# Turning layer 1's attention probabilities: 64-row transposes in pairs, one PSUM bank for the lower queries and one for the upper

## The chip, the cores and the metric

The kernel runs on one core of a Trainium2 chip. The metric is device time in microseconds (us) of one execution; the median of several executions counts. Engines are named as in the profile: PE (TensorE matmul), PEld (TensorE weight load), DVE (VectorE), ACT (ScalarE), POOL (GpSimd), SP (SyncE, which issues transfers).

## The reference, cut to what matters

The whole is a two-layer decoder. In each layer stand a self-attention, a second attention or routed experts, and a feed-forward part, with a layer norm behind each. The change touches one of these alone, the attention of layer 1: 4 sequences of 256 tokens, width 256, 32 query heads that share 8 key heads of 64 columns, a window of 128 positions to either side, and one more logit per head (the sink) that takes part in the softmax and is then dropped:

```
scores = jnp.einsum('bquh,bkuh->buqk', q, k)
scores = jnp.where(sw_mask[None, None, :, :], scores, NEG)
combined = jnp.concatenate([scores, sink_logits], axis=-1)
probs = jax.nn.softmax(combined.astype(jnp.float32), axis=-1)
attn = probs[..., :-1].astype(hidden_states.dtype)
out = jnp.einsum('buqk,bkuh->bquh', attn, v)
return jnp.einsum('bquh,uhm->bqm', out, Wo) + bo
```

All of it is fp32.

## The kernel before

`attention_1` first projects queries, keys and values, then works through 64 slots. A slot `t` is two query heads of one key head and one sequence; two slots make a group `g = t // 2`, which has its own buffer for the turned probabilities and its own output bank. Every engine has its program for all slots written out in order, and they are held together by semaphores alone.

What a slot goes through, with the lines of the kernel before:

- **score(t)** (L1123, PE): four fp32 matmuls, which the trace shows as eight rows, since each runs as two. Each uses 64 of the array's rows: head `u = 0` rows 0 to 63, head `u = 1` rows 64 to 127, and the two go to different PSUM banks (`psS`, two buffers of two banks).
- **peak(t)** (L1265, DVE): for each head and half of the queries (four blocks of 128 queries by 256 keys) it adds the mask, takes the maximum with the sink and copies the scores to `Sm`.
- **exps(t)** (L1428, ACT): the exponential of the four blocks into `Pr`, with the sum in `den`.
- **reverse(t)** (L1273, DVE): the reciprocal of the four sums. It waits for all four exponentials.
- **norm(t)** (L1470, POOL): the product of `Pr` and the reciprocals.
- **turn(t)** (L1138, PE): eight transposes of 128 queries by 128 keys, out of `Pr`, into two PSUM banks: `psT[:, 0]` takes the head `u = 0`, `psT[:, 1]` the head `u = 1`. There is one such pair of banks, so the turn of a head waits until its bank has been copied out.
- **keep(t)**: ACT copies the bank of `u = 0` (L1437), DVE that of `u = 1` (L1280), into `PT`, 512 columns each.
- **mix(g, kt)** (L1151, PE): the values times the turned probabilities, for half of the keys; two of these make a group, so each slot's turn of the loop has one.
- **store(g)** (L1284, DVE): the group's output out of PSUM, every second slot.

In PE's loop the order for a running `t` is score(t+1), turn(t-2), mix. DVE's is reverse(t-1), peak(t), keep(t-2) and, for even `t`, store. ACT's is exps(t), keep(t-2). So DVE's first step of a round waits for the exponentials of the round before, and ACT's first exponential waits for DVE's first block of the same round. Behind the last slots PE interleaves the first output projections (L1166) with the last turns.

Of the kernel before, what the change touches and what calls it, by code (L numbers as in the profile page):

```python
# [4 lines left out]

F32 = mybir.dt.float32
F32R = mybir.dt.float32r
# [3 lines left out]
ACT = mybir.ActivationFunctionType  # L11
# [3 lines left out]
P = 128  # L15
# [8 lines left out]
NC, CINTER = 16, 128  # L24
TOPK = 4
Q = P // 4
NTILE = (TOPK * NT * P + NE * (Q - 1)) // P + 1
NQ = 4 * NTILE
NSORT = (NT * P + B * (P - 1)) // P
# [8 lines left out]
def need(eng, sem, value):  # L38

    if not (isinstance(value, int) and value <= 0):  # L40
        eng.wait_ge(sem, value)
# [912 lines left out]
def attention_1(nc, c, X, one, in_place, W1, BQK, bqk, BV, bv, SK, NSK, WO1, wo1, BO1, TOK, QT, KT, V, order, unsorted, stored, W_in, w_in, loads):  # L954
# [4 lines left out]
    with ExitStack() as stack:  # L959
# [6 lines left out]
        Pr = one[:, 2056:6168].rearrange("p (i n k) -> p i n k", i=4, n=4)  # L966
        PT = one[:, 6168:10264].rearrange("p (g n) -> p g n", g=2)
# [21 lines left out]
        ps = st.ps("a1_ps", [P, 3, 2, 512])  # L989
        ends_ps = st.ps("a1_psO", [P, 2, 512])  # L990
        psX = ends_ps[:, 0, :].rearrange("p (k s) -> p k s", k=KD)
        psT = ps[:, 1].rearrange("p u (k s) -> p u k s", k=2)
        psR, psN, psP = ps[:, 1, 0, :], ps[:, 1, 1, :], ends_ps[:, 0, :]
        xT = st.sem("p1_xT")
        xk = st.sem("p1_xk")
# [14 lines left out]
        flipped = st.sem("a1_flipped")  # L1010
        copied_a = st.sem("a1_copied_a")
        copied_v = st.sem("a1_copied_v")
        mixed = st.sem("a1_mixed")
        kept = st.sem("a1_kept")
        s = {n: st.sem("o1_" + n) for n in ("made", "taken", "own", "ranked", "owned", "located", "placed",
                                           "numbered", "rowed", "ordered")}
# [31 lines left out]
        def arrived(eng, *which):  # L1048
            for i in which:
                eng.wait_ge(moved_e[i % 3], landed(i))  # L1050
                eng.wait_ge(moved_o[i % 3], landed(i))
# [7 lines left out]
        def psY(t):  # L1059
            return ps[:, 2 if t % 4 < 2 else 0, t % 2, 0:D]  # L1060

        def turned_to(g, n):

            halves = PT[:, g % 2, :].rearrange("p (h k j q) -> p h k j q", h=2, k=2, j=2)
            return halves[:, n % 2, :, n // 2, :]

        def sinks(t, n, count):
            head = (t // 2 // B) * 4 + 2 * (t % 2) + n
# [6 lines left out]
        @block.sync  # L1075
        def _(sp):
            sp.dma_start(BQK[:], bqk).then_inc(loads["bias1"], 16)
            sp.dma_start(BV, bv.to_broadcast([P, NKV1])).then_inc(loads["bias1"], 16)
            move(sp, 0, moved_e)
            sp.wait_ge(v_made, NT)  # L1080
            sp.dma_start(WO1, wo1.rearrange("(v p) o -> p v o", p=P)).then_inc(loads["wo1"], 16)
            sp.wait_ge(mixed, GROUPS)
            sp.dma_start(W_in, w_in).then_inc(loads["w_in"], 16)
            for t in range(0, NT, 2):
                keep_rows(sp, t)

        @block.tensor
        def _(pe):
# [38 lines left out]
            def turn(t):  # L1127
                pe.wait_ge(normed, t + 1)
                if t == 0:
                    pe.wait_ge(turned, LAST)  # L1130
                for u in range(2):
                    if u == 0:
                        need(pe, copied_a, t)
                    else:
                        need(pe, copied_v, t)
                    for qt in range(2):
                        for kt in range(2):
                            last = nc.tensor.transpose(psT[:, u, kt, qt * P:(qt + 1) * P],  # L1138
                                                       Pr[:, t % 4, 2 * u + qt, kt * P:(kt + 1) * P], c["ident"])
                    last.then_inc(flipped, 1)  # L1140

            def mix(g, kt):
                if kt == 0:
# [53 lines left out]
            for i, (n, g) in enumerate(jobs):  # L1197
# [4 lines left out]
                for e in range(2):  # L1202
                    for k in range(KD):
                        last = nc.tensor.matmul(ps[:, i % 3, e, :], W1[:, k, (2 * g + e) * P:(2 * g + e + 1) * P],  # L1204
                                                XT[:, k, n * 512:(n + 1) * 512],
                                                start=(k == 0), stop=(k == KD - 1))
# [32 lines left out]
        def _(dve):  # L1239
# [35 lines left out]
            def keep(t):  # L1275
                dve.wait_ge(flipped, 2 * t + 2)
                if t == 0:
                    arrived(dve, LAST - 3, LAST - 2, LAST - 1)
                need(dve, mixed, t // 2 - 1)
                nc.vector.tensor_copy(turned_to(t // 2, 2 * (t % 2) + 1), psT[:, 1, :, :]).then_inc(copied_v, 1)  # L1280

            def store(g):
                dve.wait_ge(mixed, g + 1)
# [132 lines left out]
        @block.scalar  # L1416
        def _(act):
            def exps(t):
                need(act, flipped, 2 * (t - 3))
                need(act, recip, t - 1)  # L1420
                act.wait_ge(sunk, sum(1 for n in new_sinks if n <= t))
                if t == 0:
                    act.wait_ge(roped, 2 * LAST)
                if t == 1:
                    arrived(act, LAST - 3, LAST - 2, LAST - 1)
                for n in range(4):
                    act.wait_ge(maxed, 4 * t + n + 1)
                    nc.scalar.activation(Pr[:, t % 4, n, :], Sm[:, t % 2, n, :], ACT.Exp, bias=nm[:, t % 2, n:n + 1],  # L1428
                                         scale=-1.0, accum_out=den[:, t % 2, n:n + 1]).then_inc(expd, 1)

            def keep(t):
                act.wait_ge(flipped, 2 * t + 1)
                if t == 0:
                    act.wait_ge(v_made, NT)
                    act.wait_ge(v_kept, NT)
                need(act, mixed, t // 2 - 1)
                nc.scalar.activation(turned_to(t // 2, 2 * (t % 2)), psT[:, 0, :, :],  # L1437
                                     ACT.Copy).then_inc(copied_a, 1)

            for r in range(4):  # L1440
                act.wait_ge(xT, r + 1)
                nc.scalar.activation(XT[:, :, 2 * r * P:(2 * r + 2) * P], psX[:, :, :], ACT.Copy).then_inc(xk, 1)
            nc.scalar.activation(warm[:, 0:1], c["ones"][:, 0:1], ACT.Exp)
            move(act, 1, moved_o)
            for t in range(SLOTS + LT):
                if t < SLOTS:
                    exps(t)
                if 0 <= t - LT < SLOTS:
                    keep(t - LT)
            nc.scalar.activation(warm[:, 1:2], c["ones"][:, 0:1], ACT.Sqrt)  # L1450
            for t in range(NT):
                act.wait_ge(ln.has_var, t + 1)
                nc.scalar.activation(ln.std[:, t:t + 1], ln.mv[:, t, 1:2], ACT.Sqrt,
                                     bias=c["eps"][:, 0:1]).then_inc(ln.has_std, 1)
                if t > 0 and t % 2 == 0:
                    keep_rows(act, t - 1)
            keep_rows(act, NT - 1)
# [272 lines left out]
def route(nc, c, tiles):  # L1730
# [5 lines left out]
    with ExitStack() as stack:  # L1736
# [16 lines left out]
        place = st.sb("ro_place", [P, PAIRS])  # L1753
        in_tile = st.sb("ro_in_tile", [P, PAIRS, NTILE], F32R)
        in_place = st.sb("ro_in_place", [P, PAIRS, P], F32R)
        number = st.sb("ro_number", [P, NTILE])
        empty = st.sb("ro_empty", [P, NTILE])
        over = st.sb("ro_over", [NQ // 2, 2, NE])
# [10 lines left out]
        def _(pe):  # L1769
# [23 lines left out]
            for i in range(PAIRS):  # L1793
                if i % NT == 0:
                    pe.wait_ge(s["numbered"], i // NT + 1)
                    pe.wait_ge(s["placed"], i // NT + 1)
                last = nc.tensor.matmul(psP[:, 0:NTILE], in_place[:, i, :], in_tile[:, i, :],
                                        start=(i == 0), stop=(i == PAIRS - 1))
# [17 lines left out]
        def _(dve):  # L1816
# [13 lines left out]

            link(nc.vector.tensor_scalar(full[:, :], psN[:, 0:NE], 1.0 / Q, (Q - 1) / (2.0 * Q), ALU.mult,
                                         ALU.add))
# [9 lines left out]
            link(nc.vector.tensor_tensor(first[:, :], end, full[:, :], ALU.subtract))  # L1842
            link(nc.vector.tensor_scalar(first[:, :], first[:, :], float(Q), None, ALU.mult))
            link(nc.vector.tensor_tensor(slot[:, :, :], psR[:, 0:NT * NE].rearrange("p (t e) -> p t e", t=NT),
# [17 lines left out]
            for k in range(TOPK):  # L1862
                which = slice(k * NT, (k + 1) * NT)
                for out, width, of, done in ((in_tile, NTILE, tile, "located"), (in_place, P, place, "placed")):
                    nc.vector.tensor_tensor(out[:, which, :],
# [72 lines left out]
def experts(nc, c, X, CT, tiles, W, rows, in_rows, pairs, out, loads):  # L1938
# [4 lines left out]
    with ExitStack() as stack:  # L1943
# [96 lines left out]
        def _(pe):  # L2040
            held, owners = {}, {}
            spin(nc, c, psD[:, 1], 5)
            for k in range(NTILE + 3):
# [10 lines left out]
                if j is not None:  # L2054
# [7 lines left out]
                    for kk in range(KD):  # L2062
                        for q in range(4):
                            mine = slice(q * Q, (q + 1) * Q)
                            w = (W.w_in[:, bass.ds(e * KD + kk, 1), :].rearrange("p a n -> p (a n)") if q == 0
# [4 lines left out]
                    for kk in range(KD):  # L2070
                        for q in range(4):
                            mine = slice(q * Q, (q + 1) * Q)
                            w = (W.c_in[:, bass.ds(ch * KD + kk, 1), :].rearrange("p a n -> p (a n)") if q == 0
# [14 lines left out]
                if j is not None:  # L2088
# [8 lines left out]
                    for q in range(4):  # L2097
                        mine = slice(q * Q, (q + 1) * Q)
                        w = (W.w_out[0:INTER, bass.ds(e, 1), :].rearrange("p a n -> p (a n)") if q == 0
# [362 lines left out]
```

## Time and profile before

| | |
|---|---|
| median of 3 runs | 850.3 us (850.22 to 851.81) |
| span of the profiled execution | 853.1 us |
| busy share of the span: PE, PEld | 90%, 57% |
| busy share: DVE, ACT, POOL | 72%, 54%, 50% |
| the slots of layer 1's attention | about 341 to 535 us of the span |

The profiled execution's own time is its span, first to last instruction, 853.1 us; it is 2.8 us above the median of the runs. A busy engine is not always one that sets the pace: matmul rows overlap, and a row that begins may still wait for its weights. So the stage is best read from the starts of the steps, slot by slot: the step from one start to the next is what an engine really spends.

### The profile page before, as it was taken

How to read it: one execution, taken by the hardware profiler on the slowest of the kernel's cores; microseconds unless marked ns; L12 is line 12 of the kernel's file. 1: busy time of each engine (PE TensorE's matmuls, PEld its weight loads, DVE VectorE, ACT ScalarE, POOL GpSimd, SP SyncE). 2: the span in 40 equal slices, each digit the busy share in tenths (PEclk: the TensorE clock that was granted, in tenths of full speed). 3: DMA queues.
4: the chain of work that ended last, by engine and by line, in shares of the span. 5: the costliest groups of instructions: out<-in, count | busy, mean ns of one | idle time of the engine just before them, and what ended most of it. 6: DMA issues, size and time to landing. Idle time of an engine off the chain costs nothing. (4 is left out here: it accounts for less than half of the span.)

```text
span 853.1 us, 18300 instructions
## 1 busy us (share of the span) xinstructions
PE 770.9 (90%) x5840; PEld 487.7 (57%) x5840; DVE 612.0 (72%) x2058; ACT 462.9 (54%) x1485; POOL 425.0 (50%) x424
## 2 busy tenths in 40 slices
PE   6999989897969999999999999999796699999944
PEld 3766666665844444555555555788575555555523
DVE  1667787796776777888888888342355678888856
ACT  2477887574431000888888888200233387776734
POOL 4355565562004566656666665100640178888840
PEclk9999999999979999999999999999896599999976
DMA  9500000000003666300000000150268422222225
GB/s 324 190 2 2 2 2 1 2 2 1 1 13 98 168 167 161 99 2 1 2 2 1 2 1 1 70 245 25 77 246 218 140 63 80 73 79 72 74 72 182
DMA packets 32237, 63.17 MB, mean 74 GB/s; under 512 B 6592, under 2 KB 21068, under 8 KB 31280
## 3 DMA queue, kind: packets, MB, share of 16 engines
q1 hardware_dynamic: 20704, 41.40, 15.1%
q0 software_dynamic: 4896, 11.95, 4.5%
q10 hardware_dynamic: 6544, 8.67, 3.8%
q8 instruction: 48, 0.79, 0.4%
q14 instruction: 45, 0.37, 0.1%
HBM read 41.01 MB, written 9.84 MB: 60 GB/s over the span
## 5 line engine op out<-in xcount | busy, mean ns | idle before, releaser
L1428 ACT ACTIVATE a_room<-a_room,a_nm 128x257 f32<-128x257 f32 x256 | 127.2, 499 | 100.7 <-DVE a_nm L1265 99.9
L1470 POOL TENSOR_TENSOR a_room<-a_room,a_rd 128x1024 f32<-128x1024 f32 x64 | 121.2, 1893 | 65.9 <-DVE a_rd L1273 65.5
L1265 DVE CUSTOM_DVE_ANT_0 a_room<-a_ps,table,NSK 128x256 f32<-128x256 f32 x256 | 107.8, 477 | 0.4 <-PE a_ps L1123 0.4
L836 ACT ACTIVATE l_Pr<-l_Sm,l_nm 128x128 f32<-128x128 f32 (+1 forms) x192 | 88.3, 461 | 33.0 <-DVE l_nm L656 18.9
L922 POOL TENSOR_TENSOR l_Pr<-l_Pr,l_rd 128x256 f32<-128x256 f32 (+1 forms) x80 | 81.9, 1041 | 46.8 <-DVE l_rd L670 46.6
L1123 PEld LDWEIGHTS a_ps<-room 64*128 64x128 f32 x512 | 44.1, 186 | 53.2 <-issue 48.5
L1123 PE MATMUL a_ps<-room 64*128 64x256 f32 x512 | 72.3, 402 | 0.5 <-DVE a_nm L1265 0.5
L1245 DVE SCALAR_TENSOR_TENSOR a_room<-a_ps,BQK,table 128x512 f32<-128x512 f32 x80 | 56.4, 746 | 20.5 <-PE a_ps L1204 20.5
L1138 PE MATMUL a_ps<-table,a_room 128*128 128x128 f32 x512 | 69.7, 279 | 1.1 <-ACT a_room L1437 1.1
L1204 PE MATMUL a_ps<-a_room,W 128*128 128x512 f32 x160 | 69.6, 592 | 0.0
L1151 PE MATMUL a_psO<-a_room,room 128*64 128x512 f32 x256 | 68.8, 617 | 0.0
L1138 PEld LDWEIGHTS a_ps<-table,a_room 128*128 128x128 f32 x512 | 55.0, 141 | 22.4 <-issue 21.9
L1476 POOL TENSOR_TENSOR a_room<-a_room 128x512 f32<-128x512 f32 x20 | 25.4, 1270 | 75.8 <-DVE a_room L1245 75.8
L2134 ACT ACTIVATE ex_w_in<-room 128x384 f32 x120 | 53.7, 515 | 12.1 <-issue 12.1
L1280 DVE COPY a_room<-a_ps 128x512 f32<-128x512 f32 x64 | 44.2, 691 | 20.7 <-PE a_ps L1138 14.8
L1166 PE MATMUL a_ps<-W,room 128*128 128x256 f32 x256 | 56.8, 381 | 0.0
L1166 PEld LDWEIGHTS a_ps<-W,room 128*128 128x128 f32 x256 | 48.2, 190 | 9.6 <-issue 3.2
L2182 DVE COPY ex_c_in<-room 128x512 f32 x120 | 48.7, 459 | 5.7 <-issue 5.7
L678 DVE COPY l_PT<-l_psT 128x384 f32<-128x384 f32 (+1 forms) x48 | 28.7, 598 | 33.1 <-PE l_psT L476 32.7
L2011 POOL DMA_INDIRECT pairs<-ex_y,ti_index x40 | 42.3, 1057 | 19.6 <-issue 10.9
L1204 PEld LDWEIGHTS a_ps<-a_room,W 128*128 128x128 f32 x160 | 30.2, 190 | 37.0 <-issue 36.8
L1428 ACT ACTIVATION_READ_ACCUMULATOR a_room<-a_room,a_nm 128x1 f32 x256 | 47.8, 187 | 0.0
(333 smaller groups left out, 1790.3 us busy)
## 6 DMA issues: line engine op xcount, KB each, us to landing
room<-a_room SPq DMA_DIRECT2D x96, 64.0 KB, 2.1
room<-a_room ACTq DMA_DIRECT2D x96, 64.0 KB, 2.1
room<-in_w_in SPq DMA_DIRECT2D x1, 6144.0 KB, 18.3
room<-in_c_in SPq DMA_DIRECT2D x1, 4096.0 KB
room<-pairs SPq DMA_DIRECT2D x8, 512.0 KB, 7.8
W<-in_w SPq DMA_DIRECT2D x1, 3072.0 KB, 12.7
room<-in_w_out SPq DMA_DIRECT2D x1, 3072.0 KB, 21.1
W<-in_wo SPq DMA_DIRECT2D x1, 2048.0 KB, 8.3
```

What stands on the lines that cost most here:

```text
L836: nc.scalar.activation(Pr[:, t % 4, n, 0:n_keys], Sm[:, t % 2, n, 0:n_keys], ACT.Exp, bias=nm[:, t % 2, n:n + 1], scale=-1.0, accum_out=de ...
L922: last = pool.tensor_tensor(p, p, r.unsqueeze(2).to_broadcast([P, n, n_keys]), ALU.mult)
L1123: last = nc.tensor.matmul(psS(t)[:, u, qt, :], QT[rows, kv, t % 2, b, qt * P:(qt + 1) * P], KT[rows, kv, b, :], start=True, stop=True, ski ...
L1138: last = nc.tensor.transpose(psT[:, u, kt, qt * P:(qt + 1) * P], Pr[:, t % 4, 2 * u + qt, kt * P:(kt + 1) * P], c["ident"])
L1151: last = nc.tensor.matmul(ends_ps[h * D1:(h + 1) * D1, g % 2, :], V[:, g, kt, :], halves[:, h, kt, :], start=(kt == 0), stop=(kt == 1))
L1166: last = nc.tensor.matmul(psY(t), QT[:, i // 2, i % 2, t // 2, (t % 2) * P:(t % 2 + 1) * P], WO1[:, i, :], start=(i == 0), stop=(i == 2 * ...
L1204: last = nc.tensor.matmul(ps[:, i % 3, e, :], W1[:, k, (2 * g + e) * P:(2 * g + e + 1) * P], XT[:, k, n * 512:(n + 1) * 512], start=(k == ...
L1245: last = nc.vector.scalar_tensor_tensor(out=T[:, i % 2, part, :].rearrange("p (b s) -> p b s", b=2), in0=ps[:, i % 3, e, :].rearrange("p ( ...
L1265: nc.vector.tensor_tensor_reduce(out=Sm[:, t % 2, n, 0:S], in0=psS(t)[:, n // 2, n % 2, :], in1=c["window"][:, n % 2, :], scale=-1.0, scal ...
L1428: nc.scalar.activation(Pr[:, t % 4, n, :], Sm[:, t % 2, n, :], ACT.Exp, bias=nm[:, t % 2, n:n + 1], scale=-1.0, accum_out=den[:, t % 2, n: ...
L1470: pool.tensor_tensor(p, p, rd[:, t % 2, :].unsqueeze(2).to_broadcast([P, 4, S]), ALU.mult).then_inc(normed, 1)
L2134: nc.scalar.activation(w_in[:, k % 2, n], W.w_in[:, bass.ds(held[k][n] * KD, KD), :], ACT.Copy).then_inc(s["w_in"], 1)
```

## The change

Each turn becomes sixteen transposes of 64 queries by 128 keys instead of eight of 128 by 128. They come in eight pairs, one pair for each head, half of the keys and half of the queries. The lower 64 queries of the block (`a = 0`, rows 0 to 63 of the array) go to the bank `psT[:, 0]`, the upper 64 (`a = 1`, rows 64 to 127) to `psT[:, 1]`. So each bank now holds parts of both heads, and both banks are complete only at the turn's end. Both waits for the copies of the turn before stand ahead of the first transpose.

The copies stay two, ACT's of bank 0 and DVE's of bank 1, 512 columns each. They read their bank in one piece and write it in eight runs of 64 columns, where they wrote two runs of 256. `PT` holds in the end what it held before, so mix is unchanged.

```diff
-        psT = ps[:, 1].rearrange("p u (k s) -> p u k s", k=2)
+        psT = ps[:, 1]
@@
-        def turned_to(g, n):
+        def halved(t, a):
 
-            halves = PT[:, g % 2, :].rearrange("p (h k j q) -> p h k j q", h=2, k=2, j=2)
-            return halves[:, n % 2, :, n // 2, :]
+            by_half = PT[:, (t // 2) % 2, :].rearrange("p (m j q a c) -> p m j q a c", m=4, j=2, q=2, a=2)
+            return by_half[:, :, t % 2, :, a, :], psT[:, a, :].rearrange("p (m q c) -> p m q c", m=4, q=2)
@@
-                for u in range(2):
-                    if u == 0:
-                        need(pe, copied_a, t)
-                    else:
-                        need(pe, copied_v, t)
-                    for qt in range(2):
-                        for kt in range(2):
-                            last = nc.tensor.transpose(psT[:, u, kt, qt * P:(qt + 1) * P],
-                                                       Pr[:, t % 4, 2 * u + qt, kt * P:(kt + 1) * P], c["ident"])
-                    last.then_inc(flipped, 1)
+                need(pe, copied_a, t)
+                need(pe, copied_v, t)
+                for m, (u, kt, qt) in enumerate(itertools.product(range(2), repeat=3)):
+                    for a in range(2):
+                        rows = slice(a * Q2, (a + 1) * Q2)
+                        last = nc.tensor.transpose(psT[:, a, m * Q2:(m + 1) * Q2],
+                                                   Pr[rows, t % 4, 2 * u + qt, kt * P:(kt + 1) * P],
+                                                   c["ident"][rows, rows])
+                        if m == 7:
+                            last.then_inc(flipped, 1)
@@
-                nc.vector.tensor_copy(turned_to(t // 2, 2 * (t % 2) + 1), psT[:, 1, :, :]).then_inc(copied_v, 1)
+                nc.vector.tensor_copy(*halved(t, 1)).then_inc(copied_v, 1)
@@
-                nc.scalar.activation(turned_to(t // 2, 2 * (t % 2)), psT[:, 0, :, :],
-                                     ACT.Copy).then_inc(copied_a, 1)
+                nc.scalar.activation(*halved(t, 0), ACT.Copy).then_inc(copied_a, 1)
```

PE's program in a round in mid-stage, before. Semaphores carry the name of their first user in the program: `l0_has_var` is here `normed`, `l0_rooted` is `copied_a`, `l0_self_x` is `copied_v`, `l0_copied_v` is `maxed`.

```order
L1123 MATMUL a_ps<-room 128x256 [waits l0_copied_v]
L1123 MATMUL a_ps<-room 128x256 x3
L1138 MATMUL a_ps<-table,a_room 128x128 [waits l0_rooted,l0_has_var]
L1138 MATMUL a_ps<-table,a_room 128x128 x3
L1138 MATMUL a_ps<-table,a_room 128x128 [waits l0_self_x]
L1138 MATMUL a_ps<-table,a_room 128x128 x3
L1151 MATMUL a_psO<-a_room,room 64x512 x2
```

The same round of PE after; added lines shift score to L1125 and mix to L1153, the transposes stay on L1138.

```order
L1125 MATMUL a_ps<-room 128x256 [waits l0_copied_v]
L1125 MATMUL a_ps<-room 128x256 x3
L1138 MATMUL a_ps<-table,a_room 128x64 [waits l0_self_x,l0_rooted,l0_has_var]
L1138 MATMUL a_ps<-table,a_room 128x64 x15
L1153 MATMUL a_psO<-a_room,room 64x512 x2
```

Nothing moved between the steps; the wait for DVE's copy, which stood ahead of the fifth transpose, now stands ahead of the first. The other engines keep their order, and only the form of the copies differs.

## Rows read from the trace of the kernel before

**Rows 1.** Timeline of PE in mid-stage: start us, us, engine, line, tiles, count

```profile
401.42 1.13 PE L1123 MATMUL a_ps<-room 64*128 64x256 f32 x8
402.48 1.09 PE L1138 MATMUL a_ps<-table,a_room 128*128 128x128 f32 x8
403.50 1.08 PE L1151 MATMUL a_psO<-a_room,room 128*64 128x512 f32 x4
404.51 1.13 PE L1123 MATMUL a_ps<-room 64*128 64x256 f32 x8
```

**Rows 2.** Timeline of DVE over two rounds; in brackets idle time and its releaser

```profile
401.72 0.17 DVE L1273 RECIPROCAL a_rd<-a_den 128x4 f32<-128x4 f32 x1
...
404.50 0.18 DVE L1273 RECIPROCAL a_rd<-a_den 128x4 f32<-128x4 f32 x1 [0.20 <-ACT a_room L1428]
404.62 0.48 DVE L1265 CUSTOM_DVE_ANT_0 a_room<-a_ps,table,NSK 128x256 f32<-128x256 f32 x1
...
406.70 0.69 DVE L1280 COPY a_room<-a_ps 128x512 f32<-128x512 f32 x1 [0.38 <-PE a_ps L1138]
407.31 0.68 DVE L1284 COPY room<-a_psO 128x512 f32<-128x512 f32 x1
407.91 0.17 DVE L1273 RECIPROCAL a_rd<-a_den 128x4 f32<-128x4 f32 x1
```

**Rows 3.** Timeline of ACT over the same rounds: copies and first exponentials

```profile
402.38 0.51 ACT L1428 ACTIVATE a_room<-a_room,a_nm 128x257 f32<-128x257 f32 x1 [0.79 <-DVE a_nm L1265]
...
404.37 0.57 ACT L1437 ACTIVATE a_room<-a_ps 128x512 f32<-128x512 f32 x1
405.23 0.51 ACT L1428 ACTIVATE a_room<-a_room,a_nm 128x257 f32<-128x257 f32 x1 [0.28 <-DVE a_nm L1265]
```

**Rows 4.** Waits from 352 to 533 us: total us, times, longest

```profile
DVE a_room L1280 <- PE a_ps L1138: 11.1, 29, 0.4
```

**Rows 5.** Timeline of DVE in the first rounds, before mix begins

```profile
346.44 0.18 DVE L1273 RECIPROCAL a_rd<-a_den 128x4 f32<-128x4 f32 x1 [0.41 <-ACT a_room L1428]
346.56 0.48 DVE L1265 CUSTOM_DVE_ANT_0 a_room<-a_ps,table,NSK 128x256 f32<-128x256 f32 x1
...
348.18 0.68 DVE L1280 COPY a_room<-a_ps 128x512 f32<-128x512 f32 x1
349.28 0.18 DVE L1273 RECIPROCAL a_rd<-a_den 128x4 f32<-128x4 f32 x1 [0.41 <-ACT a_room L1428]
```

**Rows 6.** Line 1138: duration ns min/median/max, first and last start

```profile
L1138 PEld LDWEIGHTS a_ps<-table,a_room x512: 137/141/146, 344.1 to 543.5; 128*128 128x128 f32 x171
L1138 PE MATMUL a_ps<-table,a_room x512: 272/273/328, 344.1 to 543.6; 128*128 128x128 f32 x171
```

**Rows 7.** Timeline, very short windows: a turn's second load, first transpose; a score's first pair

```profile
402.54 0.14 PEld L1138 LDWEIGHTS a_ps<-table,a_room 128*128 128x128 f32 x1
...
402.48 0.33 PE L1138 MATMUL a_ps<-table,a_room 128*128 128x128 f32 x1
...
401.41 0.19 PEld L1123 LDWEIGHTS a_ps<-room 64*128 64x128 f32 x2 [0.81 <-issue]
401.42 0.49 PE L1123 MATMUL a_ps<-room 64*128 64x256 f32 x2
```

**Rows 8.** Two evictions out of PSUM by line: duration ns min/median/max, starts, form

```profile
L1255 DVE TENSOR_TENSOR room<-a_psO,a_room x8: 660/692/692, 269.0 to 342.3; 128x512 f32<-128x512 f32 x8
...
L330 ACT ACTIVATE V<-p_psV x8: 383/383/384, 14.4 to 37.0; 128x256 f32<-128x256 f32 x8
```

**Rows 9.** Timeline of PE behind the last scores: a projection, then a turn

```profile
533.78 3.72 PE L1166 MATMUL a_ps<-W,room 128*128 128x256 f32 x16
537.33 1.04 PE L1138 MATMUL a_ps<-table,a_room 128*128 128x128 f32 x8
```

**Rows 10.** Busy us and granted clock (the 1.00, 0.74) of two stretches

```profile
352.00:533.00 181.00, 180.75 (x1170) 101.98 (x1172) 160.34 (x615) 149.66 (x527) 113.48 (x73) 1.00 0.01 1
...
240.00:260.00 20.00, 13.49 (x49) 9.24 (x50) 11.76 (x44) 5.92 (x12) 0.00 (x0) 0.74 0.05 15
```

More of the change, by code:

```diff
@@ L4 @@
 from contextlib import ExitStack
+import itertools
 F32 = mybir.dt.float32
@@ L26 @@
 Q = P // 4
+Q2 = P // 2
 NTILE = (TOPK * NT * P + NE * (Q - 1)) // P + 1
```

## The prediction, made before the result was known

> **What bounds the kernel now.** I read the busy table of the stage first, then PE's timeline, then DVE's and ACT's beside it, and last the waits. From 352 to 533 us PE is busy for 180.75 of 181 us at a granted clock of 1.00 (the full 2.4 GHz) [rows 10]; DVE has 160.34, ACT 149.66. That alone does not prove that PE sets the pace, since a PE row also counts time in which it waits for its weights, so look at the starts [rows 1]. Score begins at 401.42, turn at 402.48, mix at 403.50, the next score at 404.51: a slot is 1.06 + 1.02 + 1.01 = 3.09 us, one step right behind the other. On DVE two rounds take 407.91 - 401.72 = 6.19 us, which is two slots of PE [rows 2]. They are unequal: 2.78 us without a store, 3.41 with one. In the longer one DVE stands idle for 0.38 us ahead of its copy L1280, until the turn is done [rows 2]; there are 29 such waits, 11.1 us in all, none over 0.4 [rows 4]. So PE sets the pace, and the turn's end is where DVE feels it.
>
> How long would DVE and ACT take if PE were not in the way? The round without a store ends in a wait for ACT, 0.20 us [rows 2], while ACT waits for DVE ahead of its first exponential, 0.28 and 0.79 us [rows 3]. The two form a loop of their own: reciprocal, first block of peak, four exponentials, next reciprocal. In the first rounds, where no mix and no store runs yet, that loop alone gives 349.28 - 346.44 = 2.84 us [rows 5].
>
> **PE's part of the change.** A turn today is eight transposes with 7 steps from first to last start. It spans 1.09 us [rows 1], the last row takes 0.273 and the first 0.328 [rows 6], which is 0.055 of waiting for its weights; so a step is (1.09 - 0.273 - 0.055) / 7 = 0.109 us. The loads run beneath it: the second load starts 0.06 us behind the first, at 402.54 [rows 7]. A 64-column transpose should stream in half of 0.109, 0.055 us, and its load, still 128 columns wide, takes 0.06. Whether the two halves of a pair run side by side this trace cannot show for transposes; the nearest row is the score, whose two heads use the same halves of the array, and there the first two loads are both over after 0.19 us and the first two matmuls after 0.49 [rows 7]. All eight score rows of 256 columns take 1.13 us [rows 1], where sixteen full-height rows of 256 columns take 3.72, or 1.9 for eight [rows 9]. So I take 0.06 us a pair, 8 x 0.06 = 0.48 against 8 x 0.109 = 0.87: **-0.39 us a slot**. The other end, halves one after the other, each load beneath the stream before it, is 0.12 a pair, 0.96 in all, +0.09.
>
> The second gain is between score and turn. Score's last row ends at 401.42 + 1.13 = 402.55, and the first transpose gets going at 402.48 + 0.055 = 402.54: it starts only when the last score is out of the array. Behind a projection, which uses all 128 rows as the transposes do, it is not so: the projection ends at 537.50, and the turn's first row starts at 537.33, 0.17 us earlier, and without the extra 0.055 (1.04 against 1.09) [rows 9]. So a change of shape costs about 0.16 us. After the edit score and turn have the same shape, 64 rows by 128 columns, and this goes away: **-0.16**. The Trainium skill, "TensorEngine Tiling (Array Packing)", section Key Properties, says that a change of the tiling mode drains TensorE, while a change of tile alone does not; by that rule the 0.16 us goes, and the trace agrees with the two starts just named. The slot on PE becomes 3.09 - 0.39 - 0.16 = 2.54 us.
>
> **DVE's part.** PE then no longer sets the pace: two slots take 5.08 us, and DVE cannot do two rounds in that. Without the wait, copy L1280 follows peak's start by 348.18 - 346.56 = 1.62 us [rows 5]. In the round with a store, peak starts at 404.62, so the copy could start at 406.24 in place of 406.70; 0.46 us is gained (the row prints 0.38 of it as idle). The rest stays: copy to store 0.61, store to reciprocal 0.60 [rows 2]. That round becomes 0.12 + 1.62 + 0.61 + 0.60 = 2.95 us, still above the loop's 2.84, so DVE's own work sets it. The other round stays at 2.78, as ACT's exponentials end it. Two rounds: 5.73 against 6.19, **-0.46 us**, 29 times: **-13.3 us**. The printed waits alone give 11.1, the lower end. The upper end, both rounds at what the loop of DVE and ACT allows, 2.78 + 2.84 = 5.62, is 0.57 x 29 = 16.5.
>
> **The new waits.** The first transpose now waits for both copies of the turn before. Behind it on PE stand the mix and the next score. DVE's copy is over first; ACT's ends at 404.37 + 0.57 = 404.94 [rows 3]. A turn that begins at 405.0 is out by 405.0 + 0.06 + 0.48 + 0.16 = 405.7, ahead of 406.24, where DVE would take it. ACT's bank is complete only at the turn's end, no longer halfway; but ACT comes to it behind its four exponentials, at 404.37 for a turn whose last result is out at 403.57, so this is hidden by 0.8 us. POOL and SP see nothing new.
>
> **The copies** keep their 512 columns and write runs of 64. DVE already writes runs of 64 in the addition to V (L1255), in 692 ns, the same as the 0.69 of L1280 [rows 2, 8]. ACT writes runs of 16 in L330, 256 columns in 383 ns, against 0.57 us for 512 in L1437 [rows 3, 8]: nothing added per run can be seen. I take zero. ACT has 0.28 us to spare behind its copy [rows 3].
>
> **The tail.** The last two turns stand behind projections, on PE alone. Each gains 0.39 and now pays the change of shape ahead of it, 0.17: -0.2 each, -0.4 us.
>
> **Sum.** 13.3 + 0.4 = 13.7 us off the profiled execution's 853.1, giving 839.4. The runs' median is 850.3, 2.8 lower; the difference carries over, as everything behind the stage merely moves forward. 850.3 - 13.7 = **836.6 us**.
>
> **Rivals.** (1) *The pairs don't overlap fully*, and a pair costs 0.11 to 0.12 us. The Trainium skill, "TensorE: Matmul & The Clock Gate", Part 3, What overlaps and what doesn't, says that a weight load overlaps running matmuls only when the row group differs. As a mechanism of this kernel: each pair, using the same rows as the one before, would first load (0.06) and then stream (0.055), 0.115 us. Against it: today's transposes all use all 128 rows, a load takes 141 ns and a transpose 273 [rows 6], and yet a step is 0.109, so loads do run beneath. With 0.115 PE needs 3.09 - 0.16 + 8 x 0.006 = 2.98 a slot, 5.96 for two, still the bound; 0.23 x 29 = 6.7, less 0.4 lost in the tail: 844. With 0.109 it is 841, with 0.12 (halves in turn) 846. Chance 0.14.
>
> (2) *Slower*: the halves run in turn and each costs what a whole one does, 0.109, because a transpose's price is fixed and not by column. A turn is then 16 x 0.109 = 1.74, the slot 3.09 - 0.16 + 0.87 = 3.80, and 0.71 x 58 = 41 us are added: 891. It decides from 0.109 + 0.16 / 8 = 0.13 us a pair. Against it: the score rows overlap in pairs [rows 7]. Chance 0.05.
>
> (3) *No gain*: ACT's copy in eight runs takes longer than seen. Over 0.28 us more, it delays the next exponentials; at about 0.5 more, in both rounds, the 0.46 us are eaten: 850. Against it L330 [rows 8]. Chance 0.03.
>
> (4) *The clock*: PE now idles some 0.3 us a slot. Where it idled more, from 240 to 260 us, the granted clock was 0.74 [rows 10]. At that a slot is 2.54 / 0.74 = 3.4 us, 0.34 x 58 = 20 us slower: 870. Chance 0.02.
>
> **How the numbers follow.** The forecast has 0.76, its own range is 833.4 (16.5 + 0.4) to 838.8 (11.1 + 0.4). Rival 1 has 0.14; the slower side is outside. The range 833.4 to 844 leaves out some 0.2. A measurement of this kernel can tell about 0.2% (1.7 us) from no change: faster by more 0.90 (forecast and rival 1), the same 0.03, slower 0.07.
>
> **What would show it.** 1024 transposes of 64 rows and 64 columns in pairs that start together, 0.06 us from pair to pair; a turn of some 0.65 us from first start to last end, in place of 1.09; its first row no longer waiting for score's end. No wait of DVE's copy for PE between 352 and 520 us; rounds of DVE of 2.78 and 2.95 us in turn; gaps on PE ahead of the turn, ended by ACT's copy. The forecast is wrong if a pair costs over 0.1 us, if either copy is longer, or if the longer round stays above 3.0 us with the wait gone.

## The result, and the profile after

The changed kernel takes 837.1 us (median of 4 runs, 835.85 to 837.46) against 850.35 us: a ratio of 0.9844, 95% interval 0.9827 to 0.9862. Forecast were 836.6 us, a ratio of 0.984, in a range of 833.4 to 844.

The two profiled executions differ by more, 853.1 against 833.9 us. Of these 19.2 us the change explains the part in its stage. The first score begins at 332.8 us before and at 328.8 after, so 4.0 us were already lost ahead of it, in code that is the same (there the granted clock from 200 to 260 us was 0.89 in the one and 0.94 in the other). From the first to the last start of a score row it is 196.3 us before and 182.9 after: **13.4 us**, close to the 13.2 by which the medians differ. The other 1.8 us lie behind the last score, nearly all of it behind the attention of layer 1. So this stage is compared below, not the spans.

PE's timeline after, in mid-stage, the counterpart of [rows 1]:

```profile
402.06 1.14 PE L1125 MATMUL a_ps<-room 64*128 64x256 f32 x8
403.28 0.71 PE L1138 MATMUL a_ps<-table,a_room 64*128 64x64 f32 x16
403.92 1.08 PE L1153 MATMUL a_psO<-a_room,room 128*64 128x512 f32 x4
404.93 1.14 PE L1125 MATMUL a_ps<-room 64*128 64x256 f32 x8
406.13 0.71 PE L1138 MATMUL a_ps<-table,a_room 64*128 64x64 f32 x16
```

The turn spans 0.71 us in place of 1.09, and the mix starts 0.64 behind it in place of 1.02. But the slot is still 2.87 us (404.93 - 402.06), as PE now waits: score is over at 403.20, the turn begins at 403.28. The profile names no releaser for this wait; it is read from ACT's timeline, beside the rows of [rows 3]:

```profile
402.61 0.57 ACT L1439 ACTIVATE a_room<-a_ps 128x512 f32<-128x512 f32 x1
403.46 0.51 ACT L1430 ACTIVATE a_room<-a_room,a_nm 128x257 f32<-128x257 f32 x1 [0.28 <-DVE a_nm L1267]
...
405.45 0.57 ACT L1439 ACTIVATE a_room<-a_ps 128x512 f32<-128x512 f32 x1
406.34 0.51 ACT L1430 ACTIVATE a_room<-a_room,a_nm 128x257 f32<-128x257 f32 x1 [0.32 <-DVE a_nm L1267]
```

ACT's copies end at 403.18 and 406.02, and the turns start 0.10 us behind each. So it is in all 61 turns from the second to the last one ahead of the projections, where the distance to score's end varies from 0.05 to 2.9 us, and DVE's copy and POOL's product have been done for over 0.9 us. So the turn waits for ACT's copy. DVE's timeline, the counterpart of [rows 2]:

```profile
402.74 0.18 DVE L1275 RECIPROCAL a_rd<-a_den 128x4 f32<-128x4 f32 x1 [0.41 <-ACT a_room L1430]
402.86 0.48 DVE L1267 CUSTOM_DVE_ANT_0 a_room<-a_ps,table,NSK 128x256 f32<-128x256 f32 x1
...
404.48 0.69 DVE L1282 COPY a_room<-a_ps 128x512 f32<-128x512 f32 x1
405.08 0.69 DVE L1286 COPY room<-a_psO 128x512 f32<-128x512 f32 x1
405.68 0.17 DVE L1275 RECIPROCAL a_rd<-a_den 128x4 f32<-128x4 f32 x1
...
407.36 0.69 DVE L1282 COPY a_room<-a_ps 128x512 f32<-128x512 f32 x1
408.46 0.18 DVE L1275 RECIPROCAL a_rd<-a_den 128x4 f32<-128x4 f32 x1 [0.41 <-ACT a_room L1430]
```

The round with a store takes 405.68 - 402.74 = 2.94 us, the other 2.78; forecast were 2.95 and 2.78. Neither copy L1282 waits any more. DVE's waits from 350 to 510 us, where 29 waits for PE stood in [rows 4]:

```profile
DVE a_rd L1275 <- ACT a_room L1430: 11.6, 28, 0.4
```

That is the only kind left: DVE waits for ACT's exponentials, once every two rounds. Line 1138, beside [rows 6]:

```profile
L1138 PEld LDWEIGHTS a_ps<-table,a_room x1024: 133/138/143, 339.9 to 526.1; 64*128 64x128 f32 x171
L1138 PE MATMUL a_ps<-table,a_room x1024: 216/222/275, 340.1 to 526.2; 64*128 64x64 f32 x171
```

A row is 222 ns long in place of 273, with half as many columns. What a pair costs is read from the runs with more pairs below.

### The profile page after: what moved, and what is told of

Read it like the earlier page. It is cut to its first block and busy times, and to the rows that moved or that the text cites. A ratio compares the mean times of both kernels' runs of the same rounds, so it can differ in the third digit from the quotient of the medians.

```text
span 833.9 us, 19324 instructions
## 1 busy us (share of the span) xinstructions
PE 745.6 (89%) x6352; PEld 468.1 (56%) x6352; DVE 607.5 (73%) x2058; ACT 463.0 (56%) x1485; POOL 425.5 (51%) x424
## 5 line engine op out<-in xcount | busy, mean ns | idle before, releaser
L1125 PEld LDWEIGHTS a_ps<-room 64*128 64x128 f32 x512 | 44.2, 186 | 53.9 <-DVE a_nm L1267 48.8
L1125 PE MATMUL a_ps<-room 64*128 64x256 f32 x512 | 72.3, 402 | 1.4 <-DVE a_nm L1267 1.4
L1153 PE MATMUL a_psO<-a_room,room 128*64 128x512 f32 x256 | 68.8, 617 | 0.0
L1138 PEld LDWEIGHTS a_ps<-table,a_room 64*128 64x128 f32 x1024 | 38.5, 138 | 30.8 <-issue 30.7
L1138 PE MATMUL a_ps<-table,a_room 64*128 64x64 f32 x1024 | 45.4, 227 | 6.8 <-issue 1.4
L1282 DVE COPY a_room<-a_ps 128x512 f32<-128x512 f32 x64 | 43.9, 686 | 5.4 <-PE a_ps L1138 3.6
## 6 DMA issues: line engine op xcount, KB each, us to landing
W<-in_w SPq DMA_DIRECT2D x1, 3072.0 KB, 13.2
```

The costliest lines, as they stand in the source:

```text
L1125: last = nc.tensor.matmul(psS(t)[:, u, qt, :], QT[rows, kv, t % 2, b, qt * P:(qt + 1) * P], KT[rows, kv, b, :], start=True, stop=True, ski ...
L1138: last = nc.tensor.transpose(psT[:, a, m * Q2:(m + 1) * Q2], Pr[rows, t % 4, 2 * u + qt, kt * P:(kt + 1) * P], c["ident"][rows, rows])
L1153: last = nc.tensor.matmul(ends_ps[h * D1:(h + 1) * D1, g % 2, :], V[:, g, kt, :], halves[:, h, kt, :], start=(kt == 0), stop=(kt == 1))
```

## Experiments

Three things were to be told apart: whether the halves really work side by side, what the kept shape between score and turn is worth, and what sets the pace now. The theory was that of the prediction: a pair costs 0.06 us, a change of shape 0.16, and behind PE stands the loop of DVE and ACT. The rivals were that the shape alone does it, and that PE still sets the pace.

**Halves in turn.** The two loops of the turn are exchanged:

```diff
-                for m, (u, kt, qt) in enumerate(itertools.product(range(2), repeat=3)):
-                    for a in range(2):
+                for a in range(2):
+                    for m, (u, kt, qt) in enumerate(itertools.product(range(2), repeat=3)):
```

> The same sixteen 64-row transposes, but first all eight of the lower queries, then all eight of the upper ones, so that no two halves of the array work side by side; the change of shape between score and turn stays away. Theory (both parts of the gain are real: side by side, and no change of shape): a half still costs 0.06 us, a turn 16 x 0.06 = 0.96, a slot on PE 3.09 - 0.16 + 0.09 = 3.02, PE sets the pace again, two rounds 6.04: some 4 us under the kernel before, about 846 us, with DVE's waits for the turn back. Rival (the pairs don't matter, only the shape does): about the time of the changed kernel, 837 us. Rival (a weight load can't run beneath a matmul on the same rows): 0.115 us a half, 1.84 a turn, slower than before, about 890 us.

Measured: 837.2 us (0.9835, interval 0.982 to 0.985), the same as with pairs. The theory's 846 is missed, and the rival "the pairs don't matter" seems to be right. Its PE timeline says otherwise:

```profile
402.73 1.13 PE L1125 MATMUL a_ps<-room 64*128 64x256 f32 x8
403.70 0.95 PE L1138 MATMUL a_ps<-table,a_room 64*128 64x64 f32 x16
404.58 1.08 PE L1153 MATMUL a_psO<-a_room,room 128*64 128x512 f32 x4
405.59 1.13 PE L1125 MATMUL a_ps<-room 64*128 64x256 f32 x8
```

The turn takes 0.95 us, longer than 0.71, but not the 1.15 of sixteen in strict turn (the next run). The last of its sixteen rows starts 0.74 us behind the first, where fifteen steps of 0.062 are 0.93, and in mid-turn rows start in twos. The eighth transpose of the program, the last lower one, can be told by the semaphore that it raises: in all 64 turns it is the eleventh to start. So three upper ones start ahead of it, although they stand behind it in the program. And the slot, 405.59 - 402.73 = 2.86 us without a gap on PE, just fits the 5.72 us that DVE and ACT need for two rounds. So this run changed less than it was meant to, and decides nothing on the pairs. A run was needed in which no two transposes can overlap.

**Lower rows only.** All sixteen use the same half of the array:

```diff
-                        rows = slice(a * Q2, (a + 1) * Q2)
+                        rows = slice(0, Q2)
```

> The changed kernel with all sixteen transposes on the lower 64 queries, rows 0 to 63 of the array (the upper queries are left out, the lower ones are turned twice), so that no two transposes can work side by side; count, banks and copies are as they were. Theory (side by side halves the turn): 0.061 us from one to the next, the last starts 0.93 us behind the first as with sixteen pairs, a slot on PE takes 3.05 to 3.07, two rounds 6.1 to 6.15: 847 to 850 us. Rival (side by side is worth nothing, the smaller transposes and the kept shape are all): 837 us.

Measured: 849.3 us (0.9976, interval 0.996 to 0.9993). The PE timeline:

```profile
401.13 1.14 PE L1125 MATMUL a_ps<-room 64*128 64x256 f32 x8
402.10 1.15 PE L1138 MATMUL a_ps<-table,a_room 64*128 64x64 f32 x16
403.19 1.08 PE L1153 MATMUL a_psO<-a_room,room 128*64 128x512 f32 x4
404.19 1.13 PE L1125 MATMUL a_ps<-room 64*128 64x256 f32 x8
```

With the same count of transposes the turn takes 1.15 us and the slot 3.06, as the theory had it. So the halves do work side by side, and that is worth 12 us of the 13: without it next to nothing is left.

**Twelve pairs, sixteen pairs.** Four or all eight of the pairs are done twice:

```diff
-                for m, (u, kt, qt) in enumerate(itertools.product(range(2), repeat=3)):
+                blocks = list(enumerate(itertools.product(range(2), repeat=3)))
+                for i, (m, (u, kt, qt)) in enumerate(blocks[:4] + blocks):
@@
-                        if m == 7:
+                        if i == 11:
```

With sixteen it is `blocks[:8]` and `i == 15`.

> The changed kernel with four of its eight pairs of transposes done twice in each turn, so twelve pairs: 4 x 0.06 = 0.24 us more on PE in each slot, nothing else. Theory (DVE and ACT set the pace, PE has 5.73 / 2 - 2.54 = 0.32 us a slot to spare): the rounds stay at 2.78 and 2.95 us; only the last turns, which stand alone, add 3 x 0.24 = 0.7: 837 to 838.5 us. Rival (PE still sets the pace): 0.24 x 58 = 14 us more, 851 us.

> The changed kernel with every pair of transposes done twice, sixteen pairs a turn: 0.49 us more on PE in each slot. Theory: this is more than the 0.32 us to spare, a slot on PE is 2.54 + 0.49 = 3.03, PE sets the pace, two rounds 6.06 in place of 5.73: 0.33 x 29 = 9.6 and 1 to 1.5 in the tail, about 848 us. Rival (PE still sets the pace in the changed kernel): 0.49 x 58 = 28 us more, 865 us. Rival (PE has far more room): 838 us.

Measured: 837.1 us with twelve (0.9846, interval 0.9831 to 0.9861) and 849.5 with sixteen (0.9984, interval 0.9974 to 0.9994). Half as much work again in the turn costs nothing; twice the work costs 12 us. Both rivals with PE at the bound (851, 865) fall, and so does the one with far more room (838). The timeline with sixteen pairs:

```profile
403.66 1.14 PE L1125 MATMUL a_ps<-room 64*128 64x256 f32 x8
404.63 1.16 PE L1139 MATMUL a_ps<-table,a_room 64*128 64x64 f32 x32
405.72 1.08 PE L1154 MATMUL a_psO<-a_room,room 128*64 128x512 f32 x4
406.73 1.14 PE L1125 MATMUL a_ps<-room 64*128 64x256 f32 x8
```

Here PE sets the pace, so its own prices can be read: score to turn is 0.97 us (1.06 before), the turn's first row starts at 404.63, 0.17 us ahead of score's end at 404.80, and not at that end. Thirty-two halves take 1.16, as long as sixteen on one half of the array: 0.06 a pair.

**Half a store.** DVE's work alone, or the loop with ACT?

```diff
-                nc.vector.tensor_copy(QT[:, g // B, :, g % B, :],
-                                      ends_ps[:, g % 2, :].rearrange("p (j s) -> p j s", j=2)).then_inc(kept, 1)
+                nc.vector.tensor_copy(QT[:, g // B, 0, g % B, :], ends_ps[:, g % 2, 0:S]).then_inc(kept, 1)
```

> The changed kernel with the store of a group's output cut to its first 256 of 512 columns (the other half of the attention's output is left out), so DVE works 0.27 us less in the longer round and nothing else changes. Theory (behind DVE's own work stands the loop of reciprocal, first block, four exponentials at 2.84 us): the longer round falls from 2.95 to 2.84 only, and the other rises from 2.78 to 2.84 since DVE now waits in both; two rounds 5.68 in place of 5.73, 1.5 to 2 us less, about 835.5. Rival (DVE's work alone sets the pace): 0.27 x 30 = 8 us less, 829. Rival (PE sets it): 837, no change.

Measured: 835.7 us (0.9821, interval 0.9808 to 0.9835). Its DVE timeline:

```profile
403.08 0.41 DVE L1286 COPY room<-a_psO 128x256 f32<-128x256 f32 x1
403.58 0.18 DVE L1275 RECIPROCAL a_rd<-a_den 128x4 f32<-128x4 f32 x1
...
405.32 0.68 DVE L1282 COPY a_room<-a_ps 128x512 f32<-128x512 f32 x1
406.42 0.18 DVE L1275 RECIPROCAL a_rd<-a_den 128x4 f32<-128x4 f32 x1 [0.41 <-ACT a_room L1429]
```

The store is 0.27 us shorter and the kernel 1.4 us, not 8: the round without a store goes from 2.78 to 2.84. The intervals of this run and of the changed kernel overlap, so the size of the gain is not settled; that it is far from 8 us is. DVE's work is at the bound, but 0.1 us behind it stands the loop of DVE and ACT.

**Opening that loop.** DVE takes the reciprocal behind the first two blocks of peak, so ACT has maxima waiting when it is done with the slot before (cut: `peak` takes the blocks that it works on as an argument):

```diff
-                if t - 1 < SLOTS:
-                    reverse(t - 1)
-                if t < SLOTS:
-                    peak(t)
+                if t < SLOTS:
+                    peak(t, range(0, 2))
+                if t - 1 < SLOTS:
+                    reverse(t - 1)
+                if t < SLOTS:
+                    peak(t, range(2, 4))
```

> The changed kernel with DVE's reciprocal moved behind the first two blocks of peak in each round, so that ACT gets its first maxima while it still works on the slot before: the loop of reciprocal, first block, exponentials is opened. Theory (that loop holds the changed kernel at 2.78 and 2.95 us): DVE's work per two rounds is 2 x (0.12 + 1.62 + 0.61) + 0.60 = 5.3 us, ACT's 2 x (4 x 0.497 + 0.57) = 5.1, PE's 5.1; two rounds fall from 5.73 to about 5.2 to 5.3, 0.45 to 0.5 x 29 = 13 to 15 us less: about 823 us. Rival (PE or DVE's sum of work is already the bound at 5.73): 837, no change.

> The kernel before, with its eight full transposes, and the same move of DVE's reciprocal behind two blocks of peak. Theory (there PE sets the pace at 3.09 us a slot, whatever DVE and ACT do): 850 us, no change within 1.5. Rival (the loop of DVE and ACT set the pace before too, and the turn only through DVE's wait): 12 us or more less, 838 or under.

Measured: with the changed kernel 820.7 us (0.9653, interval 0.964 to 0.9666), with the kernel before 849.35 (0.999, interval 0.9978 to 1.0001). The same move is worth 16 us in the one and nothing in the other. In the kernel before PE stays at 3.10 us a slot, and DVE only waits longer for the turn:

```profile
403.07 0.69 DVE L1281 COPY a_room<-a_ps 128x512 f32<-128x512 f32 x1 [0.73 <-PE a_ps L1138]
```

In the changed one DVE goes on with hardly a pause (busy for 140.00 of the 140 us from 360 to 500); two rounds take 406.25 - 401.03 = 5.22 us:

```profile
401.03 0.18 DVE L1276 RECIPROCAL a_rd<-a_den 128x4 f32<-128x4 f32 x1
...
403.31 0.17 DVE L1276 RECIPROCAL a_rd<-a_den 128x4 f32<-128x4 f32 x1
...
406.25 0.17 DVE L1276 RECIPROCAL a_rd<-a_den 128x4 f32<-128x4 f32 x1
```

This version beats both kernels, by 16.4 us the changed one. With it PE is close to its bound again, which a turn of twelve pairs shows:

> Twelve pairs of transposes in each turn (four of the eight done twice, 0.24 us more on PE) with the reciprocal moved as well. Theory (with the loop opened PE is at its bound again, 2.54 us a slot, two slots 5.1 beside DVE's 5.3): PE's slot becomes 2.79, two 5.58, so 0.25 to 0.3 x 29 = 8 us and more above the kernel with eight pairs and the move, about 831 us, still under the changed kernel. Rival (PE has room there too): the same as with eight pairs, 823.

Measured: 833.35 us (0.9797, interval 0.9779 to 0.9815). What was free at a pace of 2.87 us now costs 12.6 us. PE's slot there, from score to score:

```profile
401.06 1.13 PE L1125 MATMUL a_ps<-room 64*128 64x256 f32 x8
...
403.87 1.13 PE L1125 MATMUL a_ps<-room 64*128 64x256 f32 x8
```

That is 2.81 us, so with eight pairs it would be 2.81 - 0.24 = 2.57.

**The change of shape by itself.** On this version, where PE's price shows, one full transpose or two more pairs (`blocks[:2]`) stand ahead of the turn; shown is the full one:

```diff
+                nc.tensor.transpose(psT[:, 0, 0:P], Pr[:, t % 4, 0, 0:P], c["ident"])
                 for m, (u, kt, qt) in enumerate(itertools.product(range(2), repeat=3)):
```

> The kernel with the reciprocal moved, and ahead of each turn one more transpose of the old shape, 128 queries by 128 keys, whose result the turn overwrites. It costs one step, 0.11 us, and adds one change of shape: score (64 rows) to 128 rows and back to 64 rows, two where there was none. Theory (a change of shape costs 0.16 us): 0.11 + 0.32 = 0.43 more on PE, a slot 2.57 + 0.43 = 3.0, two 6.0 in place of 5.22 for two rounds: 0.78 x 29 = 23 us over that kernel's 821, about 843. Rival (changes of shape cost nothing here): as with two pairs more, 825.

> The kernel with the reciprocal moved, and two of the pairs done twice, the same extra work as one full transpose but in the shape of the score and the turn: 2 x 0.061 = 0.12 us more on PE. Both theories: a slot on PE 2.57 + 0.12 = 2.69, two 5.38 in place of 5.22, 0.16 x 29 = 5 us over that kernel's 821, about 825 us. It is the measure for the run with one full transpose.

Measured: 840.9 us (0.9884, interval 0.986 to 0.9908) with the full transpose, 825.6 (0.9699, interval 0.9675 to 0.9722) with the two pairs. The PE timelines, of the full one first:

```profile
401.10 1.13 PE L1125 MATMUL a_ps<-room 64*128 64x256 f32 x8
402.16 0.33 PE L1135 MATMUL a_ps<-table,a_room 128*128 128x128 f32 x1
402.42 0.71 PE L1139 MATMUL a_ps<-table,a_room 64*128 64x64 f32 x16
403.06 1.08 PE L1154 MATMUL a_psO<-a_room,room 128*64 128x512 f32 x4
404.07 1.14 PE L1125 MATMUL a_ps<-room 64*128 64x256 f32 x8
```

and with the two pairs:

```profile
401.79 1.14 PE L1125 MATMUL a_ps<-room 64*128 64x256 f32 x8
402.76 0.78 PE L1139 MATMUL a_ps<-table,a_room 64*128 64x64 f32 x20
403.47 1.08 PE L1154 MATMUL a_psO<-a_room,room 128*64 128x512 f32 x4
404.48 1.14 PE L1125 MATMUL a_ps<-room 64*128 64x256 f32 x8
```

Slots of 2.97 and 2.69 us, in both with PE busy throughout, for nearly the same work (0.11 and 0.12): two changes of shape cost 0.28 + 0.01 us, 0.15 each.

## Why the prediction held, point by point

- **PE set the pace before**: shown. Moving the reciprocal does nothing there (849.35) and 16 us after the change.
- **0.06 us a pair**: held in size. Thirty-two halves in pairs span 1.16 us, and sixteen on one half of the array 1.15. One detail was wrong for this kernel: in its turns, which begin out of a wait, the halves of a pair don't start together but about 0.03 us apart. Two halves still take 0.06. The whole turn was put at 0.65 us and is 0.71. The run with the reciprocal moved has both kinds, since every second turn there waits for POOL's product (29 waits, 8.3 us, from 350 to 505 us):

```profile
400.89 0.66 PE L1138 MATMUL a_ps<-table,a_room 64*128 64x64 f32 x16
...
403.49 0.72 PE L1138 MATMUL a_ps<-table,a_room 64*128 64x64 f32 x16
```

In the first, which follows score without a wait, the halves of a pair start within 0.01 us, and the turn takes 0.66, close to the forecast.

- **No change of shape, -0.16 us**: shown, 0.15. The rule of the Trainium skill ("TensorEngine Tiling (Array Packing)", Key Properties: a change of mode drains, a change of tile does not) agrees with the runs: 2.97 against 2.69 us a slot. Between turn and mix the shape changes in both kernels (`128*128` to `128*64` before, `64*128` to `128*64` after), and mix starts 0.07 us ahead of the turn's end in both, so nothing new is paid there.
- **PE's new slot, 2.54 us**: 2.57 by the run with twelve pairs and the moved reciprocal.
- **DVE's rounds of 2.95 and 2.78 us**: 2.94 and 2.78. Of some 0.53 us a slot that PE gained, 0.23 show in the time (3.10 to 2.87); the rest became a wait for ACT's copy ahead of each turn.
- **The new wait costs nothing**: held in mid-stage; ACT's copy is what the turn waits for, as worked out, and DVE's copy waits for no turn between 350 and 510 us. At the stage's end it did cost something, which the next point but one shows.
- **The copies in runs of 64**: nothing added. L1282 has a median of 686 ns and L1439 of 574, against 692 and 574 before.
- **The tail, -0.4 us**: this step missed. Each of the two turns behind projections gains what was said (mix 0.64 behind the turn, not 0.97, and the turn now starts only 0.07 us ahead of the projection's end, not 0.17: about -0.23). What was left out is the turn ahead of the first projection, before and after:

```profile
531.77 1.06 PE L1138 MATMUL a_ps<-table,a_room 128*128 128x128 f32 x8 [0.25 <-ACT a_room L1437]
```

```profile
515.10 0.71 PE L1138 MATMUL a_ps<-table,a_room 64*128 64x64 f32 x16 [1.13 <-ACT a_room L1439]
```

No score stands between it and the turn before, so here PE just waits for ACT's copy. From the last score to the first projection it is 5.73 us (516.75 - 511.02) in place of 5.42 (533.78 - 528.36): 0.3 of the 0.46 is lost again. From the last score row to the last projection row it is 67.5 us in place of 67.7, some 0.2 less. So small a miss is within what the runs differ by, and the time alone would not have shown it.

- **The rivals**: that pairs don't overlap falls with the lower-rows run, and that a half costs a whole with the same run (0.06 each there). That loads can't run beneath matmuls on the same rows falls there too: 0.06 us of loading and 0.055 of streaming, one after the other, would give 0.115 a step, and it is 0.062. So the rule of the Trainium skill that rival 1 names ("TensorE: Matmul & The Clock Gate", Part 3, What overlaps and what doesn't) does not hold for these transposes. The clock stayed: the granted share is 1.00 from 345 to 525 us, though PE now has gaps (stretch, its length, busy us of PE, PEld, DVE, ACT and POOL, granted clock):

```profile
345.00:525.00 180.00, 173.58 (x1720) 94.35 (x1717) 162.79 (x633) 155.04 (x544) 118.16 (x75) 1.00 0.01 4
```

What was not foreseen: by these prices the pairs alone, with a change of shape left in, would give a slot of 2.57 + 0.15 = 2.72 us, still below the 2.87 of DVE and ACT. So in this kernel the kept shape is worth nothing yet beside the pairs. That is worked out and was not run.

## What to carry to other kernels

Before costing an edit to the engine that sets the pace, work out the time of a round on the next engines with their waits for the first one taken out; that number, here 5.73 us for two rounds, decides what shows up, not the saving itself (0.53 us a slot on PE, 0.23 in the time). Small products that use half of the array's rows can go in pairs, here one bank each (one bank for both was not tried), and are best put next to others of the same shape. And when the bound has moved, try again what was worthless before: moving one small instruction gave 16 us after this change and none ahead of it.

## What the runs showed of the hardware beyond what was expected

Matmuls that use different halves of the array's rows overlap even when they don't stand side by side in the program. With all lower halves ahead of all upper ones the turn took 0.95 us, between 0.71 for pairs and 1.15 for sixteen on one half. In every turn three of the upper ones start ahead of the last lower one, which stands ahead of them in the program. So exchanging two loops is no way to take such overlap away.

The halves of a pair start together, as the score's two heads do [rows 7], where the turn follows other work without a wait (they differ by 0.01 us or less), and some 0.03 us apart where it begins out of a wait. Why a wait does this stays open.
